# Neighbourhood attention on one core: the tiles' steps on TensorE in pairs instead of one by one

### Which function is being tuned?

```python
xn = _layernorm(x, ln1_w, ln1_b)
q, k, v = ...                       # xn @ w_qkv + b_qkv, 4 heads of 32, q scaled
kw, vw = _windows(kp), _windows(vp) # 7x7 neighbours of each of the 56x56 tokens, zero padded
attn = jnp.einsum('bnhwd,bnhwdk->bnhwk', q, kw) + rpb
attn = jax.nn.softmax(attn, axis=-1)
out = jnp.einsum('bnhwk,bnhwdk->bnhwd', attn, vw)
x = x + (out @ w_proj + b_proj)
x = x + (gelu(_layernorm(x, ln2_w, ln2_b) @ w_fc1 + b_fc1) @ w_fc2 + b_fc2)
...                                 # second layer
```

### Which lines change?

Tiles are taken in pairs (n even and n+1). In an even step TensorE runs the turn of tile n-5, out of n-7 and n-6, scores of n and n+1, and the turn of n-4; in an odd step it runs none of these. The second tile's scores get columns of their own in the same two PSUM banks; the minima of the first tile wait for the scores of both, and scores wait for minima only in even tiles. The output bank becomes a ring of eight places instead of seven, so a row may lie in two pieces, copied by two instructions; where a row ends in an odd tile its copy also waits for out of the tile after.

```diff
-        kept = tile((5, "keep"))
-        order += tile((3, "inv")) + [x for x in kept if x not in done] + tile((7, "row")) + first.get(u, [])
-        order += tile((4, "turn"), (3, "snorm"), (2, "prob"), (6, "out"), (3, "v_load"), (0, "scores"))
+        kept, row = tile((5, "keep")), tile((7, "row"))
+        paired = n % 2 == 0
+        kept = [x for x in kept if x not in done]
+        order += tile((3, "inv")) + ([] if paired else kept) + (row if paired else []) + first.get(u, [])
+        if paired:
+            order += tile((5, "turn")) + kept
+        order += tile((3, "snorm"), (2, "prob"))
+        if paired:
+            order += tile((7, "out"), (6, "out"), (0, "scores"), (-1, "scores"), (4, "turn"))
+        order += ([] if paired else row) + tile((3, "v_load"))
...
-            done = tile((4, "keep"))
+            done = tile((4, "keep")) if paired else []
...
-                if n:
+                if n and n % 2 == 0:
                     e.wait_ge(S["lmax"], n)
-                at = 448 * i + 64 * x
+                at, to = 448 * i + 64 * x, 256 * (n % 2)
...
-                        ins = e.matmul(self.psum[2 + j][c:c + 32, 0:140], self.qT[b % 2][hs, at + 32 * j:at + 32 * j + 32],
+                        ins = e.matmul(self.psum[2 + j][c:c + 32, to:to + 140], self.qT[b % 2][hs, at + 32 * j:at + 32 * j + 32],
...
-                x = n % 7
+                x = n % 8
...
-                if x == 0 and n:
+                if n % 2:
                     e.wait_ge(S["orow"], n // 7)
...
-                e.wait_ge(S["pv"], n + 1)
+                e.wait_ge(S["pv"], min(n + n % 2 + 1, NB * NT))
...
-                e.activation(self.oT[r % 3].rearrange("c (r x w) -> c x r w", r=8, x=7),
-                             self.psum[6][:, 0:448].rearrange("c (x r w) -> c x r w", x=7, r=8), ACT.Copy).then_inc(S["orow"], 1)
+                to = self.oT[r % 3].rearrange("c (r x w) -> c x r w", r=8, x=7)
+                of = self.psum[6].rearrange("c (x r w) -> c x r w", x=8, r=8)
+                x0 = 7 * r % 8
+                if x0 > 1:
+                    e.activation(to[:, 8 - x0:7], of[:, 0:x0 - 1], ACT.Copy)
+                e.activation(to[:, 0:min(7, 8 - x0)], of[:, x0:min(x0 + 7, 8)], ACT.Copy).then_inc(S["orow"], 1)
...
-                v.wait_ge(S["scores"], n + 1)
+                v.wait_ge(S["scores"], (n | 1) + 1)
...
-                        out=self.SB[n % 3][:, j, :], in0=self.psum[2 + j][:, 0:140], in1=self.biasN[:, j, :],
+                        out=self.SB[n % 3][:, j, :], in0=self.psum[2 + j][:, 256 * (n % 2):256 * (n % 2) + 140], in1=self.biasN[:, j, :],
```

### What did one profiled run look like?

The page is one execution under the profiler, slowest core; times in us unless marked ns, Lnnn a source line. Parts: engine busy times, 40 slices in busy tenths (PEclk is TensorE's granted clock), DMA queues, the critical chain, the costliest instruction groups (busy, mean ns, idle before and its releaser), DMA issues.

```text
span 1780.3 us, 76273 instructions
## 1 busy us (share of the span) xinstructions
PE 1674.0 (94%) x32219; PEld 1344.1 (75%) x32219; DVE 1322.1 (74%) x3860; ACT 1216.8 (68%) x2691; POOL 744.8 (42%) x980
## 2 busy tenths in 40 slices
PE   5899999999999989897899999999999999999897
PEld 3566676666676766697788888888888888888574
DVE  2677788888876766687577777777777777775786
ACT  5788887887877755454767777777777767774242
POOL 6554455655554544121224443334454334531011
PEclk8899999999999998998999999999999999999998
DMA  4422333333332322377614333343333343235774
GB/s 118 120 82 76 102 88 83 89 104 98 87 101 77 93 72 57 100 220 236 216 39 88 73 74 70 69 83 85 74 76 67 65 90 83 65 87 130 177 164 73
DMA packets 279286, 175.93 MB, mean 99 GB/s; under 512 B 92045, under 2 KB 272467, under 8 KB 277349
## 3 DMA queue, kind: packets, MB, share of 16 engines
q1 hardware_dynamic: 263890, 151.03, 30.5%
q0 software_dynamic: 12672, 19.63, 7.8%
q10 hardware_dynamic: 2384, 0.40, 0.1%
HBM read 100.43 MB, written 83.46 MB: 103 GB/s over the span
## 4 chain that ended last, share of the span: by engine, by line
PE 70%; DVE 12%; issue 5%; ACT 4%; POOL 4%; DMA 3%; SPq 1%; DVEq 0%; POOLq 0%; ACTq 0%
PE banks L1402 21%; PE banks L1380 11%; PE banks L1383 9%; PE banks L409 6%; DVE zone L611 4%; PE banks L403 3%; PE banks L1697 2%; PE banks L368 2%; PE banks L1684 2%; PE banks L358 2%; PE banks L416 2%; PE banks L382 2%; PE banks L456 1%; DVE st L598 1%; DVE W L653 1%
## 5 line engine op out<-in xcount | busy, mean ns | idle before, releaser
L1442 DVE COPY Gm<-banks 128x448 f32<-128x448 f32 x896 | 549.5, 638 | 181.2 <-PE banks L1380 108.1
L1421 ACT ACTIVATE Gm<-banks 128x448 f32<-128x448 f32 x896 | 515.8, 625 | 211.2 <-PE banks L1380 153.1
L1402 PE MATMUL banks<-Gm,U 128*32 128x128 f32 x12544 | 514.3, 274 | 7.4 <-POOL U L1497 5.3
L1402 PEld LDWEIGHTS banks<-Gm,U 128*32 128x32 f32 x12544 | 337.5, 110 | 50.1 <-issue 44.9
L1383 PE MATMUL banks<-V,zone 118*32 118x224 bf16 x7040 | 292.8, 259 | 3.2 <-issue 3.2
L873 POOL TENSOR_TENSOR W<-W,mx 128x280 f32<-128x280 f32 x196 | 130.6, 666 | 227.1 <-DVE mx L660 225.8
L1514 POOL DMA_DIRECT2D Yd<-Zd x106 | 82.1, 774 | 335.8 <-DMA Yd<-Zd 284.4
L1380 PE MATMUL banks<-V,zone 118*128 118x224 bf16 x1824 | 215.5, 261 | 0.5 <-ACT qT L1207 0.5
L1383 PEld LDWEIGHTS banks<-V,zone 118*32 118x32 bf16 x7040 | 193.5, 96 | 4.3 <-issue 3.3
L1380 PEld LDWEIGHTS banks<-V,zone 118*128 118x128 bf16 x1824 | 156.1, 98 | 48.1 <-issue 38.9
L523 ACT ACTIVATE W<-W,mx 128x140 f32<-128x140 f32 x392 | 156.2, 402 | 0.3
(11 more groups left out here) (191 smaller groups left out, 2616.2 us busy)
## 6 DMA issues: line engine op xcount, KB each, us to landing
W<-Vd SPq DMA_DIRECT2D x392, 49.0 KB
Yd<-YS SPq DMA_DIRECT2D x28, 448.0 KB, 4.9
Zd<-YS SPq DMA_DIRECT2D x56, 224.0 KB, 3.4
UL<-Ud SPq DMA_DIRECT2D x27, 448.0 KB, 4.5
Yd<-Zd POOLq DMA_DIRECT2D x95, 112.0 KB, 3.2
YL<-Yd SPq DMA_DIRECT2D x40, 196.0 KB
zone<-Mbf SPq DMA_DIRECT2D x28, 256.0 KB
Vd<-W SPq DMA_DIRECT2D x56, 112.0 KB
```

Of the source, the lines that this page charges most:

```text
L1402: ins = e.matmul(p[32 * x:32 * x + 32, :], self.U7[(2 * P + ch) % 3][:, sl, 8 * (3 - q):8 * (3 - q) + 32], self.Gm[:, par, r:r + 2, :], st ...
L1421: e.activation(dst, src, ACT.Copy).then_inc(S["gm_act"], 1)
L1442: v.tensor_copy(dst, src).then_inc(S["gm_dve"], 1)
```

### How fast was the old version?

| | |
|---|---|
| time before, median of 3 runs | 1782.7 us (1779.66 to 1782.99) |
| the profiled execution: its time / its span | 1781.64 / 1780.3 us |
| mean granted TensorE clock | 0.975 |
| TensorE (PE) busy | 1674.0 us, 94% |
| VectorE (DVE) busy | 1322.1 us, 74% |
| ScalarE (ACT) busy | 1216.8 us, 68% |
| GpSimd (POOL) busy | 744.8 us, 42% |
| chain that ended last | PE 70%, DVE 12%, issue 5%, ACT 4%, POOL 4%, DMA 3% |

### What did the forecast say?

The prediction took TensorE to set the end of the first layer. Its terms, -29 - 5 + 10 + 6 = -18 us, gave 1765 us, expected between 1744 and 1785 us.

### Did it help?

The edit cost 2.4% of the run time.

The changed kernel takes 1826.8 us (median of 4 runs, 1821.93 to 1832.49) against 1782.6 us: ratio 1.0242, 95% interval 1.0221 to 1.0263, 44 us slower. The forecast was 1765 us.

The account below looks back on a forecast made before the run.

Parts of the forecast that it names:

- TensorE sets the end of the first layer: First layer: the chain of waits runs almost entirely over TensorE's matmuls; VectorE holds it only in places.
- Each pair saves 0.30 us of shape changes, 29 us in all: TensorE, outs and scores: each pair pays array shape changes of 0.14 and 0.16 us once, not twice; 98 pairs, -29 us.
- The forecast gave back 6 us: Where VectorE sets the pace the saving is not collected: a quarter of the rest returned, +6 us.
- Two outs and two scores suffice to fill the gap until ScalarE's copy: Long step: they occupy TensorE while the second turn needs ScalarE's 0.58 us copy of the first, except at 14 finished rows.
- The scores' wait for minima falls, 5 us off with the turns: TensorE's waits: scores wait on row minima once per pair and turns get later data, together -5 us.
- A finished row costs 10 us more at the second turn: In 14 of 28 rows a 0.53 us row copy must first wait for the outs: some 0.7 us each, +10 us.
- The way to the other side that was named: Every long step: ScalarE reaches the first turn's copy late, 0.5 us stall x 98 less 29 us, about 1803 us; slower: 0.15.

Follow-up runs that it names:

- a kernel of 1782.0 us: Kernel before with only outs and scores taken in pairs, turns left one per step: 1782.0 us, ratio 0.9985 (0.9968 to 1.0001).

### Why was the prediction wrong?

The main cause of the 44 us is the place of the first turn in the long step. ScalarE takes its work in the order of the kernel's list; its copy of a turn used to wait for the turn of the step before and now waits for a turn that TensorE does in the same step. In the 14 steps in which a row's first gelus follow that copy, the gelus start late: 2.35 us in the row looked at, reckoned from the step's first turn. TensorE reaches the second MLP product 0.36 us earlier, and its wait there grows by 2.72 us, from 0.31 to 3.03. It waits so, up to 3.03 us, in 12 of the 14 rows. This was shown from both sides: with the first turn moved one step earlier in these 14 steps alone the kernel took 1791.4 instead of 1826.8 us, and with those 14 steps alone held in a kernel of 1782.0 us it took 1818.6. The second MLP product waits 31 us more than before (33.8 against 2.9) and takes 7 us more itself (112.6 against 105.6), as in some rows it ran at a lower granted clock after its wait. That is 38 of the 44 us; the rest is not itemised.

Point by point:

- "TensorE sets the end of the first layer": only in part, and this is the first step that failed. With half of each product with V left out of the kernel before, 21.6 us of TensorE work went and 5.5 us of time (interval 2.5 to 8.6). The chain of waits in the kernel before was read in one stretch that is not typical. Summed over its pieces, TensorE has 40 of the 50 us from 590 to 640 us, but from 250 to 500 us it has 19 to 39% of each 50 us and VectorE 36 to 49%, although TensorE is busy for 95.5 of the 100 us from 250 to 350 us. A high busy share did not mean that a microsecond off TensorE comes off the time.
- "Each pair saves 0.30 us of shape changes, 29 us in all": right on TensorE (0.14 + 0.16 us measured), wrong as time. With outs and scores alone in pairs the kernel was at 0.9985 (0.9968 to 1.0001), so between nothing and 6 us arrived. The forecast gave back 6 us, a quarter of its net saving of 24; four fifths or more of the 29 us did not arrive. Which engine's work holds the pace then was not isolated by a run: the chain of the kernel before points to VectorE between 250 and 500 us, and GpSimd's divisions and ScalarE's copies end most of the turns' waits with outs and scores in pairs (18.5 and 16.3 us).
- "Two outs and two scores suffice to fill the gap until ScalarE's copy": true for the turn, whose waits fell from 20.4 to 11.4 us, and beside the point. This is the step that turned the sign: ScalarE's wait for the first turn was put at nothing in the sum, and its price was 35 to 37 us. The question asked was how long TensorE waits for the copy; the one left out was how long ScalarE waits for the turn (89.8 us against 29.2) and what stands behind the copy in ScalarE's order.
- "The scores' wait for minima falls, 5 us off with the turns": the turns' wait fell by 9 us, the scores' rose by 15.6 us. With the 14 steps freed the scores waited as long and the time was 1791.4 us, so this did not make the loss.
- "A finished row costs 10 us more at the second turn": the turns' waits fell in all, so it did not show there. In the trace of the changed kernel ScalarE's copy of a row in two pieces waits for those outs in ten long steps; the second turn waited behind it in two of them, 0.35 and 0.98 us. In the other eight the scores ahead of that turn had already waited 0.65 to 2.12 us for minima, and the copy was done in time.
- The way to the other side that was named was ScalarE reaching the first turn's copy late in every long step, so that the second turn stalls 0.5 us in each: 1803 us. The engine was right, the place was not: not the second turn but the gelus behind the copy were late, and mostly in 14 of 98 steps. With turns in pairs alone, nothing else changed, the kernel took 1825.9 us, the full loss.

An attempt to cure it by moving the MLP of every second row a step later, so that the second product falls in a long step, gave 1856.0 us: its wait fell to 3.0 us, and the turns' wait for ScalarE's copies rose from 10.9 to 29.3 us, as the copies now stood behind the gelus. An engine that is late and keeps its order shows it wherever it is next waited for.

### What carries over to other kernels?

When a step is moved, follow the wait from both ends: not only how long the busy engine waits for its helper, but how long the helper, keeping its order of work, now waits for the busy engine, and which later work of the helper is waited for next. Before a saving on the busiest engine is counted as time, follow the chain over the whole stage and not over one stretch, and take some of the engine's work away in the kernel as it is to see how much of it arrives; here a quarter did. Regroup parts separately: the harmless half of this change (outs and scores) and the harmful one (turns) would each have shown in one run.

### What did the runs show of the hardware?

In the changed kernel the second MLP product took 5.39 us in some rows after its 3.03 us wait, where it takes 3.7. The granted clock of that stretch in the changed kernel, TensorE having stood idle almost throughout the 3.1 us before it (us; busy us and instructions of PE, PEld, DVE, ACT, POOL; granted clock, DMA share, GB/s):

```profile
357.70:363.10 5.40, 5.38 (x34) 5.40 (x35) 0.17 (x1) 3.37 (x8) 1.88 (x2) 0.68 0.12 26
```

The same product in the kernel before, with no such gap:

```profile
364.30:368.00 3.70, 3.70 (x34) 3.70 (x35) 1.45 (x7) 3.69 (x11) 3.16 (x5) 1.00 0.25 72
```

A mean of 0.68 lies between the two levels, 1.2 and 2.4 GHz, so part of the stretch ran at the lower one. Five of the twelve rows that waited were slow: four took 5.38 or 5.39 us, about 1.7 us more each, and one 6.56 us, some 9.5 us in all. Others took 3.72 us after the same wait of 3.03 us. A wait of this length thus sometimes costs its own length and half as much again. It also came after shorter waits: in the kernel with the turns held in 14 steps, TensorE waited 1.22 us, did a turn, and waited 1.19 us, and then the product took 5.38 us in one row (granted clock 0.68) and 3.72 us in another (1.00). Why one row falls to the lower clock and another does not, no run shows.
